# Small work of a transformer pipeline moved to other places: one power for both norms on GpSimd, stacks on partitions 28 to 99, keys' scratch in another layout

## The diff under test

The tables of places are rewritten, the power of both norms becomes one GpSimd instruction of four columns, and VectorE no longer adds epsilon or negates the mean; GpSimd does. The second norm's statistics and aggregation are now split over two steps. The stacks lie on partitions 28 to 99, under 28 rows of zeros which the products read as well. Parts of queries and keys go to two scratch tensors by four DMAs instead of one, and the keys' rows are read back as 24 rows in one dimension, where it was 8 by 3.

```diff
-KMAX = PARTS * PARTS * D
+ROW0 = 28
+KMAX = ROW0 + PARTS * PARTS * D
...
-PE_AT = {"x1T": 0, "xnT": 1, "q": 4, "z": 5, "mrow": 8, "k": 9, "y0": 11, "y1": 12, "v": 15}
-ACT_AT = {"x1T": 0, "xnT": 1, "o_sb": 3, "mrow": 8, "xn_0": 12, "xn_1": 14, "v": 15}
-DVE_AT = {"mxp1": 0, "mxp2": 1, "st1_0": 2, "st1_1": 3, "var1": 4, "x2_0": 5, "x2_1": 6, "recip": 10, "x1": 12,
-          "st2_0": 13, "st2_1": 14, "var2": 15}
-
-QK_OUT_AT = [{(0, 0): 4, (0, 1): 5, (0, 2): 6, (1, 0): 9, (1, 1): 10, (1, 2): 11},
-             {(0, 0): 4, (0, 1): 6, (1, 0): 9, (1, 1): 11}]
+PE_AT = {"x1T": 1, "xnT": 1, "q": 4, "mrow": 5, "k": 8, "z": 9, "y0": 12, "y1": 13, "v": 15}
+ACT_AT = {"x1T": 1, "xnT": 2, "o_sb": 3, "mrow": 5, "xn_0": 12, "xn_1": 13, "v": 15}
+DVE_AT = {"mxp1": 0, "st2_1": 1, "mxp2": 2, "aggr2": 3, "st1_0": 4, "st1_1": 5, "aggr1": 6, "x2_0": 10, "x2_1": 10,
+          "recip": 12, "x1": 14, "st2_0": 15}
+
+QK_OUT_AT = [{(0, 0): 4, (0, 1): 6, (0, 2): 7, (1, 0): 8, (1, 1): 9, (1, 2): 10},
+             {(0, 0): 4, (0, 1): 6, (1, 0): 8, (1, 1): 10}]
...
-POOL_ORDER = ["rstd2", "x1b", "splits", "rstd1", "norm", "xb", "rope"]
+POOL_ORDER = ["x1b", "xb", "splits", "norm", "rstd", "rope"]
...
-        parts_dram = nc.dram_tensor("parts_dram", [2, 2, PARTS, 128, T], BF16, kind="Internal").ap()
+        q_dram = nc.dram_tensor("q_dram", [2, PARTS, D, H, T], BF16, kind="Internal").ap()
+        k_dram = nc.dram_tensor("k_dram", [2, D, PARTS, H, T], BF16, kind="Internal").ap()
...
-        SMALL = {"x1T": (-3, x1T_ok, 0), "q": (5, q_ok, 0), "mrow": (1, mrow_ok, 0), "y": (-2, x1_ok, 0),
-                 "xnT": (5, xnT_ok, 1), "z": (-3, x2_ok, 1), "k": (5, k_ok, 1), "v": (2, v_ok, 1)}
+        SMALL = {"x1T": (-3, x1T_ok, 0), "mrow": (1, mrow_ok, 0), "k": (5, k_ok, 0), "y": (-2, x1_ok, 0),
+                 "xnT": (5, xnT_ok, 1), "q": (5, q_ok, 1), "z": (-3, x2_ok, 1), "v": (2, v_ok, 1)}
...
-                    sp.dma_start(parts_dram[n.ring(4, 2)].rearrange("w s p t -> p (w s) t"),
-                                 part[:, n.ring(4, 2)].rearrange("p w s t -> p (w s) t")).then_inc(parts_out, 16)
+                    sp.dma_start(q_dram[n.ring(4, 2)].rearrange("s d h t -> (d h) s t"), part[:, n.ring(4, 2), 0]
+                                 ).then_inc(parts_out, 16)
+                    for a in range(PARTS):
+                        sp.dma_start(k_dram[n.ring(4, 2), :, a], part[:, n.ring(4, 2), 1, a]).then_inc(parts_out, 16)
...
-                    q_rows = parts_dram[n.ring(3, 2), 0].rearrange("s (d h) t -> (s d) (h t)", d=D)
-                    sp.dma_start(qs[0:KMAX, n.ring(3, 4)],
+                    q_rows = q_dram[n.ring(3, 2)].rearrange("s d h t -> (s d) (h t)")
+                    sp.dma_start(qs[ROW0:KMAX, n.ring(3, 4)],
                                  q_rows.unsqueeze(1).broadcast_to((PARTS * D, PARTS, H * T))).then_inc(stacks_in, 16)
-                    k_rows = parts_dram[n.ring(3, 2), 1].rearrange("s (d h) t -> d s (h t)", d=D)
+                    k_rows = k_dram[n.ring(3, 2)].rearrange("d s h t -> (d s) (h t)")
                     for a in range(PARTS):
-                        sp.dma_start(ks[a * PARTS * D:(a + 1) * PARTS * D, n.ring(3, 4)], k_rows
+                        sp.dma_start(ks[ROW0 + a * PARTS * D:ROW0 + (a + 1) * PARTS * D, n.ring(3, 4)], k_rows
                                      ).then_inc(stacks_in, 16)
...
-                if job == "rstd1" and n.has(6):
-
-                    reach(pool, ve1_ok, n, 1, 7)
-                    nc.gpsimd.tensor_tensor(rstd1[:, :], ve1[:, :], half_neg[:, :], ALU.pow).then_inc(rstd1_ok, 1)
-                    reach(pool, rstd1_ok, n, 1, 7)
-                    nc.gpsimd.tensor_tensor(mr1[:, :], nm1[:, :], rstd1[:, :], ALU.mult).then_inc(mr1_ok, 1)
+                if job == "rstd" and (n.has(6) or n.has(-3)):
+
+                    low, high = (0 if n.has(-3) else TT), (2 * TT if n.has(6) else TT)
+                    both = slice(low, high)
+                    if n.has(-3):
+                        reach(pool, aggr2, n, 1, -2)
+                        reach(pool, x2_ok, n, 1, -3)
+                    if n.has(6):
+                        reach(pool, aggr1, n, 1, 7)
+                        reach(pool, xn_ok, n, 1, 6)
+                    nc.gpsimd.tensor_tensor(ve[:, both], mv[:, both, 1], eps[:, both], ALU.add).then_inc(ve_ok, 1)
+                    reach(pool, ve_ok, n, 1, 7)
+                    nc.gpsimd.tensor_tensor(rstd[:, both], ve[:, both], half_neg[:, both], ALU.pow).then_inc(rstd_ok, 1)
+                    if n.has(6):
+                        nc.gpsimd.tensor_tensor(nm1[:, :], mv[:, TT:2 * TT, 0], minus_one[:, :], ALU.mult
+                                                ).then_inc(nm1_ok, 1)
+                        reach(pool, rstd_ok, n, 1, 7)
+                        reach(pool, nm1_ok, n, 1, 7)
+                        nc.gpsimd.tensor_tensor(mr1[:, :], nm1[:, :], rstd[:, TT:2 * TT], ALU.mult).then_inc(mr1_ok, 1)
...
+                nc.vector.memset(qs[0:ROW0], 0.0).then_inc(zeros_ok, 1)
+                nc.vector.memset(ks[0:ROW0], 0.0).then_inc(zeros_ok, 1)
...
-                if off == 6:
-                    reach(dve, xn_ok, n, 1, 6)
-                    nc.vector.tensor_scalar(nm1[:, :], mv[:, :, 0], -1.0, None, ALU.mult)
-                nc.vector.tensor_scalar(ve[:, :], mv[:, :, 1], LN_EPS, None, ALU.add).then_inc(ve_sem, 1)
```

More of the change, by code:

```diff
@@ L22 @@
 PARTS = 3
-KMAX = PARTS * PARTS * D
+ROW0 = 28
+KMAX = ROW0 + PARTS * PARTS * D
 KALL = KMAX + 2
 STACKS = 16 * (1 + PARTS)
+PARTS_OUT = 16 * (1 + PARTS)
 LN_EPS = 1e-5
@@ L150, in build @@
         lo2 = sb("lo2", [50, 128])
-        half_neg = sb("half_neg", [128, TT])
+        half_neg = sb("half_neg", [128, 2 * TT])
+        eps = sb("eps", [128, 2 * TT])
+        minus_one = sb("minus_one", [128, TT])
         averages = sb("averages", [128, 128])
@@ L182, in build @@
         x1T = sb("x1T", [128, T])
-        st1 = sb("st1", [128, TT, 6])
-        mv1 = sb("mv1", [128, TT, 2])
+        stat = sb("stat", [128, 2 * TT, 6])
+        mv = sb("mv", [128, 2 * TT, 2])
+        ve = sb("ve", [128, 2 * TT])
+        rstd = sb("rstd", [128, 2 * TT])
         nm1 = sb("nm1", [128, TT])
         mr1 = sb("mr1", [128, TT])
[L187 to L192, removed]
         ps_st = ctx.enter_context(nc.psum_tensor("ps_st", [128, 3, TT, T], F32))
@@ L202, in build @@
         setup_pe, setup_dve, setup_pool = sem("setup_pe"), sem("setup_dve"), sem("setup_pool")
+        zeros_ok = sem("zeros_ok")
         xa_in = sem("xa_in")
@@ L212, in build @@
         aggr1, aggr2 = sem("aggr1"), sem("aggr2")
-        stats1, ve1_ok, rstd1_ok, mr1_ok, xn_ok = sem("stats1"), sem("ve1_ok"), sem("rstd1_ok"), sem("mr1_ok"), sem("xn_ok")
+        stats1, stats2, mr1_ok, xn_ok = sem("stats1"), sem("stats2"), sem("mr1_ok"), sem("xn_ok")
+        ve_ok, nm1_ok, rstd_ok = sem("ve_ok"), sem("nm1_ok"), sem("rstd_ok")
         xnT_ps, xnT_ok = sem("xnT_ps"), sem("xnT_ok")
@@ L226, in build @@
         y_ps, xb_ok, x1_ok, x1b_ok = sem("y_ps"), sem("xb_ok"), sem("x1_ok"), sem("x1b_ok")
-        stats2, ve2_ok, rstd2_ok = sem("stats2"), sem("ve2_ok"), sem("rstd2_ok")
         x1T_ps, x1T_ok = sem("x1T_ps"), sem("x1T_ok")
         z_ps, x2_ok = sem("z_ps"), sem("x2_ok")
-        SMALL = {"x1T": (-3, x1T_ok, 0), "q": (5, q_ok, 0), "mrow": (1, mrow_ok, 0), "y": (-2, x1_ok, 0),
-                 "xnT": (5, xnT_ok, 1), "z": (-3, x2_ok, 1), "k": (5, k_ok, 1), "v": (2, v_ok, 1)}
+        SMALL = {"x1T": (-3, x1T_ok, 0), "mrow": (1, mrow_ok, 0), "k": (5, k_ok, 0), "y": (-2, x1_ok, 0),
+                 "xnT": (5, xnT_ok, 1), "q": (5, q_ok, 1), "z": (-3, x2_ok, 1), "v": (2, v_ok, 1)}
         ORDER = [[name for name in SMALL if SMALL[name][2] == bank] for bank in range(2)]
@@ L253, in build @@
         N_CONST = 16 * (len(PACKS) - 1)
-        N_FIXED = 20
+        N_FIXED = 22
         def pair_of(tensor, n, off):
@@ L326, in step @@
                     reach_all(sp, n,
-                              (parts_out, 16, 4, 0),
+                              (parts_out, PARTS_OUT, 4, 0),
                               (stacks_in, STACKS, 3, 0),
                               (st_ps, 16, 0, 0))
-                    q_rows = parts_dram[n.ring(3, 2), 0].rearrange("s (d h) t -> (s d) (h t)", d=D)
-                    sp.dma_start(qs[0:KMAX, n.ring(3, 4)],
+                    q_rows = q_dram[n.ring(3, 2)].rearrange("s d h t -> (s d) (h t)")
+                    sp.dma_start(qs[ROW0:KMAX, n.ring(3, 4)],
                                  q_rows.unsqueeze(1).broadcast_to((PARTS * D, PARTS, H * T))).then_inc(stacks_in, 16)
-                    k_rows = parts_dram[n.ring(3, 2), 1].rearrange("s (d h) t -> d s (h t)", d=D)
+                    k_rows = k_dram[n.ring(3, 2)].rearrange("d s h t -> (d s) (h t)")
                     for a in range(PARTS):
-                        sp.dma_start(ks[a * PARTS * D:(a + 1) * PARTS * D, n.ring(3, 4)], k_rows
```

(61 more changed lines are left out.)

## What the kernel has to compute

```python
def _layernorm(x, axis=-1, eps=1e-05):
    m = jnp.mean(x, axis=axis, keepdims=True)
    v = jnp.var(x, axis=axis, keepdims=True)
    return (x - m) / jnp.sqrt(v + eps)
...
# attention a: H = 16 heads of D = 8
q = _rope(proj(Wq, bq))
k = _rope(proj(Wk, bk))
v = proj(Wv, bv)
scores = jnp.einsum('bhtd,bhsd->bhts', q, k) / scale
attn = jax.nn.softmax(scores, axis=-1)
out = jnp.einsum('bhts,bhsd->bhtd', attn, v)
...
# feed-forward
lilora_weight = up_aux @ (lora_up @ (lora_down @ down_aux))
base = jnp.einsum('bsi,oi->bso', hidden_states, W) + b
delta = jnp.einsum('bsi,oi->bso', hidden_states, lilora_weight)
return base + ALPHA * delta
...
x = x + _L0_attn_a_ref(_layernorm(x, axis=-1), ...)
x = x + _L0_ffn_ref(_layernorm(x, axis=-1), ...)
x = x + _L0_attn_b_ref(_layernorm(x, axis=-1), ...)
x = x + _L0_ffn_ref(_layernorm(x, axis=-1), ...)
```

## Where the time went without the edit

| | before |
|---|---|
| time, median of 3 runs | 1132.22 us (1132.17 to 1141.47) |
| the profiled execution: its own time, its span | 1131.18 us, 1129.4 us |
| busy: PE (TensorE's products) | 1024.4 us, 91% |
| busy: DVE (VectorE) | 868.5 us, 77% |
| busy: ACT (ScalarE) | 845.9 us, 75% |
| busy: POOL (GpSimd) | 652.8 us, 58% |
| mean granted TensorE clock | 0.976 of full speed |
| DMA queue of the kernel, share of 16 engines | 48.4% |
| token-major products `ps_mx` (L670): idle of PE before them, released by DVE `mx` | 58.7 us |
| reciprocal `rinv` (L596): idle of DVE before it, all released by the DMA `rs<-o_sb` | 76.5 us in 64 of them |
| the chain that ended last: PE, DMA, DVE | 56%, 17%, 15% of the span |
| of it the DMA `rs<-o_sb` | 16% |

### Its profile

How to read it: one execution, slowest core, us unless ns; L and a number is a source line. 1 busy time by engine, 2 the same in 40 slices (tenths; PEclk the granted TensorE clock), 3 DMA queues, 4 the chain that set the end, 5 groups by cost and what they waited for, 6 DMA issues and landing times.

```text
span 1129.4 us, 30618 instructions
## 1 busy us (share of the span) xinstructions
PE 1024.4 (91%) x9868; PEld 667.1 (59%) x9868; DVE 868.5 (77%) x2121; ACT 845.9 (75%) x1857; POOL 652.8 (58%) x728
## 2 busy tenths in 40 slices
PE   3698998998999899989999999999999999998995
PEld 1355665655665566656566666666666666665663
DVE  2577887887887788787788788888888888787852
ACT  3368788778888788877678777878788787786672
POOL 6856777777777777775444544455444554353223
PEclk9999999999999999999899999999999999998997
DMA  2535545555555545545544545555455554454411
GB/s 98 157 109 133 141 131 131 131 135 134 143 139 126 145 127 134 148 129 131 132 140 137 152 133 147 142 159 144 135 144 141 158 143 137 128 147 116 112 45 49
DMA packets 141707, 148.68 MB, mean 132 GB/s; under 512 B 23474, under 2 KB 123954, under 8 KB 132274
## 3 DMA queue, kind: packets, MB, share of 16 engines
q1 hardware_dynamic: 141626, 147.65, 48.4%
HBM read 110.92 MB, written 34.60 MB: 129 GB/s over the span
## 4 chain that ended last, share of the span: by engine, by line
PE 56%; DMA 17%; DVE 15%; issue 6%; POOL 2%; ACT 2%; SPq 1%; DVEq 0%; ACTq 0%; POOLq 0%
PE ps_pv L683 17%; DMA rs<-o_sb 16%; PE ps_mx L670 15%; DVE mx L570 12%; PE ps_st L659 12%; PE ps_small L729 3%; PE ps_small L735 3%; PE ps_small L714 1%; PE ps_small L711 1%; PE ps_small L743 1%; ACT o_sb L473 1%; SPq L319 1%; DVE mv L544 1%; DMA ks<-parts_dram 1%; POOL vpad L361 1%
## 5 line engine op out<-in xcount | busy, mean ns | idle before, releaser
L570 DVE TENSOR_REDUCE mx<-ps_mx 128x2 f32<-128x512 f32 x1024 | 681.5, 683 | 130.6 <-PE ps_mx L670 122.7
L457 ACT ACTIVATE pt<-ps_st 128x512 f32<-128x512 f32 x1024 | 596.7, 600 | 217.2 <-PE ps_st L659 213.3
L670 PE MATMUL ps_mx<-ks,qs 72*128 72x256 bf16 x2048 | 407.3, 281 | 70.9 <-DVE mx L570 58.7
L659 PE MATMUL ps_st<-qs,ks 74*128 74x256 bf16 x2048 | 398.4, 277 | 0.6 <-ACT pt L457 0.5
L683 PE MATMUL ps_pv<-pt,vpad 128*32 128x256 f32 x4096 | 281.2, 393 | 0.8 <-ACT pt L457 0.5
L670 PEld LDWEIGHTS ps_mx<-ks,qs 72*128 72x128 bf16 x2048 | 176.1, 100 | 174.5 <-DVE mx L570 137.9
L659 PEld LDWEIGHTS ps_st<-qs,ks 74*128 74x128 bf16 x2048 | 179.8, 98 | 132.5 <-issue 65.6
L369 POOL TENSOR_TENSOR rstd<-ve,half_neg 128x2 f32<-128x2 f32 x64 | 44.9, 701 | 332.0 <-DVE ve L550 330.9
L683 PEld LDWEIGHTS ps_pv<-pt,vpad 128*32 128x32 f32 x4096 | 108.5, 110 | 102.0 <-issue 37.8
L412 POOL TENSOR_TENSOR qk_cos<-qk_raw,pack_second 128x512 f32<-128x512 f32 x32 | 40.5, 1265 | 93.5 <-ACT qk_swap L447 93.5
L393 POOL TENSOR_TENSOR ctxn<-o_sb,rb 128x512 f32<-128x512 f32 x64 | 81.3, 1270 | 10.5 <-DMA rb<-rsum_dram 10.0
(11 more groups left out here) (68 smaller groups left out, 1064.6 us busy)
## 6 DMA issues: line engine op xcount, KB each, us to landing
qs<-parts_dram SPq DMA_DIRECT2D x64, 576.0 KB
ks<-parts_dram SPq DMA_DIRECT2D x192, 192.0 KB
parts_dram<-part SPq DMA_DIRECT2D x64, 384.0 KB, 5.7
rb<-rsum_dram SPq DMA_DIRECT2D x128, 128.0 KB
xa<-in_x SPq DMA_DIRECT2D x16, 256.0 KB, 4.1
xr<-in_x SPq DMA_DIRECT2D x16, 256.0 KB, 4.1
mid<-x SPq DMA_DIRECT2D x16, 256.0 KB, 6.5
xa<-mid SPq DMA_DIRECT2D x16, 256.0 KB, 3.2
```

Source lines behind the costliest of these rows:

```text
L457: nc.scalar.activation(pt[:, u, h % 4], ps_st[:, ST_BANK[h]], ACT.Exp, scale=float(D) ** -0.5).then_inc(exp_ok, 1)
L570: nc.vector.tensor_reduce(mx[:, n.ring(2, 2), :, h], ps_mx[:, h % 2], AX, ALU.max, negate=True).then_inc(mx_ok, 1)
L659: last = mm(ps_st[:, ST_BANK[h], s], ks[0:KALL, r, h, s * 128:s * 128 + 128], qs[0:KALL, r, h, :], start=True, stop=True)
L670: last = mm(ps_mx[:, h % 2, i], qs[0:KMAX, r, h, i * 128:i * 128 + 128], ks[0:KMAX, r, h, :], start=True, stop=True)
```

## Measured

The edit saved 3.5% of the run time.

The changed kernel takes 1089.43 us (median of 4 runs, 1088.45 to 1091.14), against 1132.2 us before on the same chip; the ratio is 0.965, with a 95% interval from 0.959 to 0.970.

A forecast was written before the change was run, and what follows sets the result against it. TensorE was taken as nearly full, losing time mainly to VectorE's wait at the reciprocal for the sums' DMA. Gains of 35 and 8 us take 1132 less 43 to about 1090 us, 8 times in 10 between 1070 and 1122.

The forecast's parts named there:

- The wait: VectorE at the reciprocal, for the sums' small DMA: 19.7 us in nine steps, 2.2 us each, costing 1.4 us per step.
- moving the reciprocal from place 10 to 12: VectorE's reciprocal comes about 2 us later, sums still leave at place 3; covers most of the 2.2 us wait.
- the keys' loads on more engines: Keys' loads, spread over more engines, should finish sooner and let the sums land earlier as well; no size given.
- the rows of zeros cost nothing and the fill stays: Rows of zeros and three more DMA issues per step cost nothing on the path; fill and drain stay.
- 35 us from the first half: 32 steps of the first half go from 17.1 to about 16.0 us each, giving 35 us.
- 8 from the second: Second half, with little idle at the reciprocal, goes from about 16.0 to 15.7 us a step, giving 8 us.
- the joined power and the operations taken from VectorE: Additions taken from VectorE and the norms' joined power on GpSimd: help little, since neither engine is full.
- The feared late power on GpSimd: Norms' power 1.5 us late for VectorE's place 10 every step: 96 us lost, about 1185 us; slower by over 1%: 0.06.

## Review

### Why the prediction had the right time and the wrong cause

**The main cause** is the position of the stacks in SBUF, the 72 rows of query and key parts that each step loads. With nothing changed but their partitions, from 0 to 71 to 28 to 99 under 28 rows of zeros, the kernel before goes from 1140.5 us beside it to 1098.6 us (ratio 0.966, 0.959 to 0.972); the whole change has a ratio of 0.965. With all of the change but the partitions it takes 1167 us, 2.5% slower than before. A kernel that loads to 0 to 71 while its products read 100 rows, as in the changed kernel, takes 1170 us, so it is the side of the loads that counts and not the products. The stacks' rows themselves take less: a packet of 8192 bytes 417 instead of 516 ns, the loads of a step 9.5 instead of 10.8 us from their first issue to their last packet, and with the new scratch 10.2 instead of 11.5. The sums' small transfer behind them ends 7.7 instead of 8.4 us after its issue, VectorE's wait at the reciprocal falls from 76.5 to 13.6 us, and a step from 16.17 to 15.50 us.

That loads finish sooner when they are spread over more of SBUF's inlets is what the Trainium skill says ("SBUF — State Buffer", section "Door 1: The DMA port swizzle"): what counts is how many of 16 ports a range of partitions reaches, and partitions 32 to 63 lie on the ports of 0 to 31. By its formula, as an estimate, the queries' load of 72 rows reaches 10 of the ports on 0 to 71, and 28 to 99 all 16; each of the three keys' loads of 24 rows reaches 6 at either position. The runs agree in direction (the loads of a step 9.5 against 10.8 us); none of them varied the number of ports by itself, so the mechanism below the position is the page's and not shown here.

**The wait was read rightly, and what would shorten it wrongly.** The prediction said that TensorE is nearly full in the second half and loses its time in the first at the reciprocal, where VectorE waits for the sums' DMA behind the stacks' loads. From 400 to 560 us TensorE is now busy for 157.60 us, where it was 146.76.

**The step that failed: moving the reciprocal from place 10 to 12 covers most of the wait.** Moved alone in the kernel before, it makes it 2.5% slower (1168 us) and leaves 69.0 of 76.5 us of waiting; put back to 10 in the changed kernel it costs nothing (1087.7 us). The prediction held the landing of the sums for a fixed time. It is not: SyncE issues the reciprocals' transfers, then the next stacks, then the sums, all in program order. With the reciprocal two places later the stacks go out later, the sums follow them at 3.8 us instead of 5.3, and the sums' last packet ends 11.4 us after their issue instead of 8.4. In the changed kernel the same move takes this landing from 8.1 to 10.4 us; there the loads leave room for it. How the later landing adds up to 2.5% is open: no run broke the circle of stacks, sums, reciprocal and stacks, and the slower kernel's granted clock was lower as well (0.958 against 0.976).

**The second reason given, the keys' loads on more engines, failed too.** The Trainium skill ("DMA: Bandwidth & Descriptors", section "Why a DMA increments its semaphore by 16 and not by 1") lets the largest number up to 16 that divides the slowest dimension on both sides set the number of engines, which would give, as an estimate, 8 for rows read as 8 by 3 and 12 for 24 rows. No run here shows these numbers of engines, and the effect that one would hope for isn't there: with the old scratch the changed kernel takes 1088.1 us, with the new one 1089.4, the loads of a step 10.3 and 10.2 us, and the packets of the new one 554 us in sum where those of the old take 494.

**That the rows of zeros cost nothing and the fill stays was wrong by 8.7 us.** The two fills take 6.88 us each on VectorE at the start; the first reciprocal comes at 105.1 us with them and at 96.4 us without, all else but the partitions alike. The products over 100 rows do cost nothing (278 ns against 281).

**The sum came out by luck: two errors cancelled.** It counted 35 us from the first half and 8 from the second (its own step of 0.3 us less over 32 steps would be 9.6), and nothing at the start. Measured, the 63 steps gave 51.7 us, and a longer start took 12.0 back. The first half's step was put at 16.0 us and is 15.6: from 80 to 560 us the trace has 4731 products, at 154.2 a step, where it had 4352, a step of 17.0. From 560 to 1040 us it has 4710, where it had 4599: 15.7 against 16.1 us, as said.

**What the new places, the joined power and the operations taken from VectorE are worth** depends on where the loads go. With the stacks on 28 to 99 they and the new scratch bring 1098.6 down to 1089.4 us by time, but the ratios, 0.966 and 0.965, don't tell the two kernels apart. The traces show a step of 15.35 instead of 15.50 us, and TensorE's wait for VectorE before the token-major products falls from 34.8 to 10.5 us. With the stacks from partition 0 the same edits make the kernel 2.5% slower, as much as the later reciprocal does alone; no run there put the other edits in without it. The feared late power on GpSimd did not show: VectorE waits for it for 20.3 us in three waits, all behind 1040 us, where the pipeline empties.

**The clock mostly follows.** In the kernel before TensorE stopped for 2.39 us at 547.68 us, for want of a row maximum held up by the reciprocal, and the granted clock fell (busy time by stretch):

```profile
544.00:548.00 4.00, 3.67 (x38) 2.31 (x36) 1.32 (x3) 3.14 (x8) 0.19 (x1) 1.00 0.62 156
548.00:552.00 4.00, 1.94 (x14) 1.05 (x18) 2.89 (x7) 1.21 (x3) 0.00 (x0) 0.73 0.17 45
552.00:556.00 4.00, 4.00 (x29) 2.59 (x22) 1.20 (x4) 1.49 (x5) 0.00 (x0) 0.50 0.33 88
556.00:560.00 4.00, 4.00 (x29) 2.24 (x27) 3.54 (x10) 2.02 (x5) 3.55 (x4) 0.50 0.62 168
560.00:564.00 4.00, 4.00 (x46) 2.63 (x38) 2.98 (x10) 3.29 (x7) 2.07 (x4) 0.99 0.38 106
```

At the lower level (0.50 is 1.2 GHz) four microseconds hold 29 products and at the upper 38 to 46. From 80 to 1040 us the kernel before stands at the lower level for about 33 us in all, and the changed kernel shows no such stretch. At 29 products in 4 us, where the changed kernel's first half has 39, this is worth some 9 of the 51.7 us, an estimate from these rows. But two kernels with loads from partition 0, at mean clocks of 0.959 and 0.980, take 1167 and 1170 us: there the transfers set the pace whatever the clock.

### What to carry to other kernels

Where a large load of fewer than 128 rows shares a queue with small transfers that the critical engine waits for, try its position on the partitions before its place in time; 28 rows of zeros were free in the products here, and paid for once, at the start. Before moving a wait's place, follow the program order of the queue once around: if what waits also releases the next transfers, moving it later can move the landing later too. And test a part of a combined change alone before crediting it: here the right total hid three wrong terms, the reciprocal's place, the keys' layout and the free start.

### What was unexpected of the hardware

The position of the loads alone is worth about 40 us in the kernel before (ratio 0.966) and 70 to 80 us in the changed one (ratios 1.028 and 0.965, 1170 and 1089 us, with the products' 100 rows and fills of 6.88 us in both), at equal bytes and equal packets. A fill of 28 partitions by 8192 words of 32 bits took 6.88 us on VectorE, one of 36 partitions the same, with 1.65 us of issue before it in the changed kernel.
